# Five stage borders reworked in a fused graph network kernel, and ACT's copy of x moved ahead of the root in the scores

## What was changed

1. The statistics of both batchnorms are read from PSUM rather than from the copy in SBUF, and the bias is added to the mean afterwards. ACT's copy of a hidden tile comes after the statistics of it, and the second layer's last copy after the aggregate.
2. The first four tile steps of the recurrence are visited in the last turns of the graph layers (stages 16 to 19 on PE, 17 to 20 on ACT and DVE), in banks that are free by then.
3. In the scores the first softmax half is loaded after tile 7 has been stored, not after tile 8.
4. After the root of score tiles 0 and 1 ACT does one spare sigmoid.
5. The last output tile is computed, normalized and stored in two halves, with its second half in other banks and its last rows on DVE.
6. In the scores ACT visits `copy_x` ahead of `root`, and DVE `x_low` ahead of `shift2`.
7. Seven semaphores of the setup become counts of one.

```diff
-        def affine(dve, link, mv, aff, gamma, beta, aff_ok):
+        def affine(dve, link, mv, aff, bias, gamma, beta, root_done, aff_ok):
+            link(dve.tensor_tensor(mv[:, :, 0], mv[:, :, 0], bias, ALU.add))
+            dve.wait_ge(root_done, 1)
             link(dve.reciprocal(aff[:, :, 1], aff[:, :, 0]))
...
                 def stats(t, s, j, at):
                     for k in range(2):
-                        dve.wait_ge(hp_done, 2 * t + k + 1)
-                        dve.bn_stats(st1[:, k, t, :], HP[:, k, ds(t * TC, TC)]).then_inc(stat_done, 1)
+                        dve.wait_ge(hid_done, 2 * t + k + 1)
+                        dve.bn_stats(st1[:, k, t, :], pHid[s][k][:, :]).then_inc(stat_done, 1)
...
                 def stats(t, s, j, at):
-                    dve.wait_ge(op_done, t + 1)
-                    dve.bn_stats(st2[:, t, :], tile_of(OP, t)).then_inc(stat_done, 1)
+                    dve.wait_ge(out_done, t + 1)
+                    dve.bn_stats(st2[:, t, :], pOut[s][:, :]).then_inc(stat_done, 1)
...
                 dve.bn_aggr(mv2[:, :], st2[:, :, :]).then_inc(var_done, 1)
-                dve.wait_ge(root_done, 1)
+                keep(NT - 1, (NT - 1) % 2)
+                dve.wait_ge(var_done, 1)
...
+            HEAD_BANKS = (0, None, 2, 3), (4, None, 0, 2), (3, None, 4, 0), (2, None, 3, 4)
+            HEAD = len(HEAD_BANKS)
...
+            def in_head(visit, first):
+
+                def stage(n):
+                    def act_on(t, s, j, at):
+                        if t == 0:
+                            visit(STEPS[n], STEPS[n - 1] if n else None)
+                    return act_on
+                return [(first + n, stage(n)) for n in range(HEAD)]
...
                     if ts.n == 0:
                         pe.wait_ge(lw_split, PARTS)
+                        pe.wait_ge(layers_agl_done, NT)
+                        pe.wait_ge(layers_h1p_done, NT - 1)
+                    elif ts.n == 1:
+                        pe.wait_ge(layers_h1p_done, NT)
                     if ts.pi == 0:
-                        pe.wait_ge(h_low_done, GT if ts.n < GT else NT)
+                        pe.wait_ge(h_low_done, GT if ts.n < HEAD else NT)
...
                 def root(t, s, j, at):
                     n2.root(act, t, s)
+                    if t < 2:
+                        act.activation(spare_gate[:, t:t + 1], eps[:, :], ACT.Sigmoid)
...
+                    if t == NT - 1:
+                        pe.wait_ge(last_y, 1)
+                        rows_of(t, s, range(2)).then_inc(last_o, 1)
+                        pe.wait_ge(y_sb, t + 1)
+                        rows_of(t, s, range(2, TB)).then_inc(o_ps, 1)
+                        return
...
                 def shift3(t, s, j, at):
                     n3.shift(dve, t, s)
+                    if t == NT - 1:
+                        dve.wait_ge(n3.sh_done, t + 1)
+                        dve.wait_ge(o_out[s], 16 * j)
+                        for b in range(2, TB):
+                            dve.tensor_scalar(os_[:, s, b, :], z3[:, s, b, :], n3.rs[:, s, b:b + 1], n3.sh[:, s, b:b + 1],
+                                              ALU.mult, ALU.add).then_inc(last_dve, 1)
...
-                    if t == 8:
+                    if t == 7:
                         load_scores(0)
...
-                in_turns(NT, conv + turn_others + after(LAYERS_AT, layers))
-                (cells,) = cells_pe(pe)
+                cells_head, cells_body = cells_pe(pe)
+                in_turns(NT, conv + turn_others + after(LAYERS_AT, layers + cells_head))
+                (cells,) = cells_body()
...
-                              apply3, high, root, copy_x, leaky, copy_s, copy_y, root3])
+                              apply3, high, copy_x, root, leaky, copy_s, copy_y, root3])
...
-                              once(25, halves[1].subtract, dve), stats3, once(24, halves[1].copy, dve), shift2,
-                              once(23, halves[1].scan, dve), x_low, stats2, weigh, keep_logs])
+                              once(25, halves[1].subtract, dve), stats3, once(24, halves[1].copy, dve), x_low,
+                              shift2, once(23, halves[1].scan, dve), stats2, weigh, keep_logs])
```

More of the change, by code:

```diff
@@ L292, in adj_resnorm_kernel @@
         logs = sb("logs", [P, EC])
+        spare_gate = sb("spare_gate", [P, 2])
         n2, n3 = Norm(top, "n2", eps[:, 0:1]), Norm(top, "n3", eps[:, 0:1])
@@ L438, in adj_resnorm_kernel @@
         early_chain, affine_chain = sem("early_chain"), sem("affine_chain")
-        ident_ok, ones_ok, adjT_sb, vec_ok, hat_ok = (sem(n) for n in ("ident_ok", "ones_ok", "adjT_sb", "vec_ok", "hat_ok"))
+        ident_ok, front_sb = sem("ident_ok"), sem("front_sb")
+        ONES_SB, DIAG_SB, DEG_SB, ADJ_T_SB, SCALED_SB, HAT_T_SB, VEC_SB = range(1, 8)
         mix_done, hid_done, low_done, hp_done, turned_ps, turned_sb, sorted_ps, edges_sb, rank_ok, perm_ok = (
@@ L455, in setup @@
             adj_in, w1_in, vec_in = (sem(n) for n in ("adj_in", "w1_in", "vec_in"))
-            front_ps, norm_ok, deg_ok, deg_root, scaled_ok = (
-                sem(n) for n in ("front_ps", "norm_ok", "deg_ok", "deg_root", "scaled_ok"))
+            front_ps, deg_root = sem("front_ps"), sem("deg_root")
             ADJ_T, COLS, W1_T, HAT_T, VEC = range(1, 6)
@@ L489, in on_pe @@
                 pe.transpose(pA[:, 0:P], A_sb[:, :], ident[:, :]).then_inc(front_ps, 1)
-                pe.wait_ge(norm_ok, 1)
-                pe.wait_ge(ones_ok, 1)
+                pe.wait_ge(front_sb, DIAG_SB)
+                pe.wait_ge(front_sb, ONES_SB)
                 pe.matmul(pL[:, 0:1], A_norm[:, :], ones[:, 0:1], start=True, stop=True).then_inc(front_ps, 1)
@@ L496, in on_pe @@
                 ins.then_inc(front_ps, 1)
-                pe.wait_ge(scaled_ok, 1)
+                pe.wait_ge(front_sb, SCALED_SB)
                 pe.transpose(pA[:, P:2 * P], scaled[:, :], ident[:, :]).then_inc(front_ps, 1)
@@ L503, in on_act @@
             def on_act(act):
-                act.wait_ge(deg_ok, 1)
+                act.wait_ge(front_sb, DEG_SB)
                 act.activation(deg[:, 5:6], deg[:, 4:5], ACT.Sqrt).then_inc(deg_root, 1)
@@ L510, in on_dve @@
                 dve.memset(a_heads[:, :], 0.0)
-                dve.memset(ones[:, :], 1.0).then_inc(ones_ok, 1)
+                dve.memset(ones[:, :], 1.0).then_inc(front_sb, 1)
                 dve.wait_ge(adj_in, 16)
@@ L522, in on_dve @@
                 link(dve.tensor_tensor(deg[:, 3:4], deg[:, 2:3], pL[:, 0:1], ALU.add))
-                dve.reciprocal(deg[:, 4:5], deg[:, 3:4]).then_inc(deg_ok, 1)
+                dve.reciprocal(deg[:, 4:5], deg[:, 3:4]).then_inc(front_sb, 1)
                 dve.wait_ge(front_ps, ADJ_T)
-                dve.tensor_copy(adjT[:, :], pA[:, 0:P]).then_inc(adjT_sb, 1)
+                dve.tensor_copy(adjT[:, :], pA[:, 0:P]).then_inc(front_sb, 1)
                 dve.wait_ge(deg_root, 1)
-                dve.tensor_scalar(scaled[:, :], A_norm[:, :], deg[:, 5:6], None, ALU.mult).then_inc(scaled_ok, 1)
+                dve.tensor_scalar(scaled[:, :], A_norm[:, :], deg[:, 5:6], None, ALU.mult).then_inc(front_sb, 1)
                 dve.wait_ge(front_ps, W1_T)
@@ L602, in mix @@
                     if t == 0:
-                        pe.wait_ge(hat_ok, 1)
+                        pe.wait_ge(front_sb, HAT_T_SB)
                     pe.wait_ge(x_in_a[t % X_SLOTS], 16 * (t // X_SLOTS) + 16)
@@ L615, in hidden @@
                     else:
-                        pe.wait_ge(vec_ok, 1)
+                        pe.wait_ge(front_sb, VEC_SB)
                     for k in range(2):
@@ L651, in copy_hidden @@
                     for k in range(2):
-                        act.wait_ge(hid_done, 2 * t + k + 1)
+                        act.wait_ge(stat_done, 2 * t + k + 1)
                         act.activation(HP[:, k, ds(t * TC, TC)], pHid[s][k][:, :], ACT.Identity,
@@ L661, in vectors @@
                     if t == 3:
-                        dve.wait_ge(vec_ok, 1)
+                        dve.wait_ge(front_sb, VEC_SB)
                         dve.tensor_tensor(lstm_b[:, :], vec[:, V_BIH:V_BHH], vec[:, V_BHH:V_ALL], ALU.add)
@@ L684, in on_dve @@
                     dve.bn_aggr(mv1[:, k, :], st1[:, k, :, :]).then_inc(var_done, 1)
-                dve.wait_ge(root_done, 1)
-                affine(dve, link, mv1, aff1, vec[:, V_G1:V_G1 + 2], vec[:, V_BE1:V_BE1 + 2], aff1_ok)
+                dve.wait_ge(var_done, 2)
+                affine(dve, link, mv1, aff1, vec[:, V_B1:V_B1 + 2], vec[:, V_G1:V_G1 + 2], vec[:, V_BE1:V_BE1 + 2], root_done, aff1_ok)
                 dve.wait_ge(turned_ps, 1)
@@ L809, in copy, with keep @@
                 def copy(t, s, j, at):
+                    if t < NT - 1:
+                        keep(t, s)
+                def keep(t, s):
                     dve.wait_ge(out_done, t + 1)
@@ L828, in count_ends @@
```

(114 more changed lines are left out.)

17 lines of the change are left out of this document (9 added, 8 removed).

## The computation

```python
x = _layernorm(x + _L0_gnn_ref(x, adj, ...))   # batchnorm(relu(batchnorm(A_hat x W1' + b1)) W2' + b2)
x = _layernorm(x + _L1_gnn_ref(x, W, adj, bias))  # three adjacency parts, three weights
x = _layernorm(x + _L2_gnn_ref(x, adj, ...))   # h = relu(adj (x Wg0 + bg0)); h = relu(adj (h Wg1 + bg1));
    # for p in 1..4: an LSTM over windows of p nodes of h; its last state replaces the window's last node
x = _layernorm(x + _L3_gnn_ref(x, ..., src, dst))  # 256 edges, 4 heads:
    # e = a . leaky_relu(q[src] + q[dst]) + log(adj[src, dst]); softmax over the edges of one src;
    # y = sum over edges of attn * v[dst]; y @ W_out.T
```

## Baseline

| what | us |
|---|---|
| median of 3 runs | 631.73 (631.04 to 631.88) |
| the profiled execution's own time | 632.14 |
| its span | 630.3 |
| PE busy | 600.9 (95%) |
| DVE busy | 514.0 (82%) |
| ACT busy | 471.7 (75%) |
| POOL busy | 163.2 (26%) |
| share of PE in the chain that ended last | 83% |
| share of ACT, of DVE in it | 7%, 6% |

### One profiled run, no edit

The page is one execution under the profiler, slowest core; times in us unless marked ns, Lnnn a source line. Parts: engine busy times, 40 slices in busy tenths (PEclk is TensorE's granted clock), DMA queues, the critical chain, the costliest instruction groups (busy, mean ns, idle before and its releaser), DMA issues.

```text
span 630.3 us, 11300 instructions
## 1 busy us (share of the span) xinstructions
PE 600.9 (95%) x3806; PEld 519.4 (82%) x3806; DVE 514.0 (82%) x1443; ACT 471.7 (75%) x870; POOL 163.2 (26%) x259
## 2 busy tenths in 40 slices
PE   7999979999999999999999999999996998999994
PEld 5884469999989986788899899887776887888894
DVE  4997869888578869999898887877889897758995
ACT  3888778888774478888788676666589898856765
POOL 3224429898662000000000000000224765300000
PEclk9999989999999999999999999999998999999998
DMA  5443012111000000000000000000000000001222
GB/s 146 136 119 99 2 42 60 52 51 35 2 2 1 1 1 1 2 0 1 2 1 1 2 1 1 1 2 0 1 1 2 3 6 13 4 14 51 69 68 84
DMA packets 32784, 16.93 MB, mean 27 GB/s; under 512 B 1964, under 2 KB 32728, under 8 KB 32728
## 3 DMA queue, kind: packets, MB, share of 16 engines
q1 hardware_dynamic: 31672, 15.69, 8.7%
q10 hardware_dynamic: 1056, 0.52, 0.3%
HBM read 11.76 MB, written 4.46 MB: 26 GB/s over the span
## 4 chain that ended last, share of the span: by engine, by line
PE 83%; ACT 7%; DVE 6%; issue 2%; DMA 1%; SPq 1%; POOL 0%; ACTq 0%
PE banks L1321 35%; PE banks L966 6%; PE banks L741 4%; PE banks L1634 3%; PE banks L608 3%; PE banks L1516 2%; PE banks L1141 2%; PE banks L1505 2%; PE banks L1647 2%; PE banks L1131 2%; PE banks L1113 2%; PE banks L947 2%; PE banks L948 2%; PE banks L949 2%; ACT G L1331 2%
## 5 line engine op out<-in xcount | busy, mean ns | idle before, releaser
L1331 ACT ACTIVATE G<-banks,lstm_b 128x512 f32<-128x512 f32 (+1 forms) x252 | 152.9, 636 | 49.3 <-PE banks L1321 40.1
L1321 PE MATMUL banks<-T_hi,WT_hi 128*128 128x512 f32 (+1 forms) x252 | 94.8, 376 | 1.2 <-DVE S_lo L1378 0.6
L1321 PE MATMUL banks<-T_lo,WT_hi 128*128 128x512 f32 (+1 forms) x252 | 93.8, 372 | 0.0
L1321 PE MATMUL banks<-T_hi,WT_lo 128*128 128x512 f32 (+1 forms) x252 | 93.8, 372 | 0.0
L1453 POOL TENSOR_TENSOR hs<-T_hi,T_lo 128x512 f32<-128x512 f32 x16 | 21.4, 1339 | 260.3 <-DVE T_lo L1378 252.2
L1370 DVE TENSOR_TENSOR G<-G 128x512 f32<-128x512 f32 (+1 forms) x72 | 46.9, 652 | 15.9 <-ACT G L1337 14.6
L120 DVE BATCH_NORM_STATS2 n_st<-z 128x6 f32<-128x128 f32 x256 | 55.9, 281 | 2.2
L1321 PEld LDWEIGHTS banks<-T_hi,WT_hi 128*128 128x128 f32 x252 | 47.3, 188 | 10.9 <-ACT G L1331 1.1
L1321 PEld LDWEIGHTS banks<-T_hi,WT_lo 128*128 128x128 f32 x252 | 47.5, 188 | 8.3
L1321 PEld LDWEIGHTS banks<-T_lo,WT_hi 128*128 128x128 f32 x252 | 47.4, 188 | 7.2
L1321 PE MATMUL banks<-S_hi,WT_hi 128*128 128x512 f32 (+1 forms) x144 | 51.9, 361 | 0.0
(11 more groups left out here) (248 smaller groups left out, 1569.0 us busy)
## 6 DMA issues: line engine op xcount, KB each, us to landing
xs_c<-in_x_dram SPq DMA_DIRECT2D x16, 256.0 KB, 2.8
out_dram<-os_ SPq DMA_DIRECT2D x16, 256.0 KB, 2.3
xs_a<-in_x_dram SPq DMA_DIRECT2D x14, 256.0 KB, 2.9
Wn<-in_L_gnn_Wih_dram SPq DMA_DIRECT2D x4, 256.0 KB, 3.6
score_rows<-sT SPq DMA_DIRECT2D x64, 4.0 KB
Wn<-in_L_gnn_Whh_dram SPq DMA_DIRECT2D x3, 256.0 KB, 5.0
xs_a<-in_x_dram ACTq DMA_DIRECT2D x2, 256.0 KB, 4.0
eT<-score_rows SPq DMA_DIRECT2D x2, 128.0 KB, 2.0
```

What stands on the lines that cost most here:

```text
L1321: ins = pe.matmul(cols(ts.banks[g], ts), w, h, start=(i == 0), stop=(i == len(parts) - 1))
L1331: act.activation(cols(G[:, ts.slot, g, :], ts), cols(ts.banks[g], ts), ACT.Tanh if g == G_ else ACT.Sigmoid, bias=lstm_b[:, 4 * ts.pi + g: ...
```

## Timing with the edit

New time over old: 1.0174, so slower.

The changed kernel takes 643.37 us (median, 642.87 to 644.02). Against the runs of the kernel before beside it, the ratio is 1.0174, with a 95% interval of 1.014 to 1.0209: it is slower by 1.7%, where 1.4% faster was forecast. Its profiled span is 641.1 us against 630.3, 10.8 us more.

What follows compares the result with a forecast made beforehand. PE was taken to bound the kernel almost everywhere, with gains only at stage borders: 4 + 2.5 + 2 + 0.7 + 0.5 = 9.7 us, taken as 9, giving 622.7 us, range 619.5 to 626.5.

Steps and rivals of the forecast that it cites:

- five terms: Gains at stage borders: recurrence start 4 us, softmax load 2.5, last output tile 2, batchnorm statistics 0.7, entering the scores 0.5.
- the forecast 0.5: First batchnorm's border: statistics from PSUM drop the copy ahead of the last sums, gaining 0.5 us.
- The recurrence's ramp: Between graph layers and recurrence: moving four tile steps under the layers' last turns hides an ACT-bound ramp, gaining 4 us.
- Entering the scores: Scores' start: x's low part ahead of reciprocal and shift, and the sigmoid table loaded in spare ACT time, gain 0.5 us.
- steady rounds of the scores: Steady scores: the chain is PE alone, so the new order neither helps nor hurts there.
- single path to slower: Scores: root and shift come late, 16 rounds grow 1 us each, DVE overfull in woven turns; 639 us; slower had chance 0.03.
- The softmax load: Scores: first softmax load queued one tile sooner, about 4.5 us; PE gets back its 2.5 us wait for the scan.
- The split last tile: Kernel's end: two halves overlap copy, product and sums (about 1.2 us), share last rows (0.7), smaller stores (0.2): 2 us.
- The second batchnorm's border: Second batchnorm: statistics from PSUM drop a 0.76 us copy, most returning as the postponed copy beside the root; 0.2 us left.

Runs made afterwards that it cites:

- the two kernels that had the clock at its full level there: Changed kernel with the hidden layer's part undone, 632.77 us; and it with that part, the woven tile steps and the spare sigmoids undone, 630.75 us.
- the two kernels with 17.8 and 17.9 us: The changed kernel itself, 643.37 us (17.8); and it with the hidden layer's part and the woven tile steps undone, 630.77 us (17.9).

## Looking back

### Why the prediction was wrong

The forecast was 622.7 us, in a range up to 626.5; measured were 643.37.

The prediction summed small gains at the borders between stages. Three of its five terms failed, and the first of them decides the outcome.

**The main cause: a loop in the hidden layer.** The prediction priced reading the first batchnorm's statistics from PSUM only at the border, as 0.5 us won behind the last tile. It put the 16 rounds ahead of that border at nothing and never followed the new order through them. In a round ACT copies the tile that PE has mixed by the adjacency matrix, DVE computes its low part (what the copy's rounding left over), PE makes the hidden tile of two banks from both, and ACT copies these. To read a bank first on DVE and then on ACT, the change makes ACT's copy of a hidden tile wait for the statistics. ACT works in program order, so while it waits it also holds back its copy of the next mixed tile; DVE takes that tile's low part only behind the copy, and the next statistics only behind the low part. The round became low part 0.69, first statistics 0.61, two copies about 1.2, copy of the mixed tile 0.58, with short gaps 3.12 us, where PE's own work needs 2.29. ACT's square root behind the first batchnorm's statistics came 10.3 us later, and the span grew by 10.8. With this part undone and all else of the change kept the kernel took 632.77 us beside 634.45 of the kernel before; put alone into the kernel before it made 645.17 us beside the same 634.45. With statistics still from PSUM and all waits kept, but ACT's copies of the hidden tiles visited one turn later in its list, it took 632.22 us beside 634.45, and rounds were 2.29 us again. So neither PSUM nor sharing a bank was slow; the place of the wait in ACT's program was. What the border itself gives can be read there too: that root came at 48.8 us, and at 49.0 with the part undone, so 0.2 us of the forecast 0.5.

DVE and ACT do have to take turns on the bank. The Trainium skill, "PSUM — Partial Sum Buffer", section "PSUM bank collisions raise a hardware error", says the hardware does not arbitrate between two engines on one bank and the same 32 partitions and raises an error instead, for two reads as well. No run here shows a collision; all kernels order the two reads.

**The recurrence's ramp did not exist.** The prediction took 4 us from the start of the recurrence, where the chain of the kernel before showed ACT and DVE between 228.15 and 243.54 us, and read it as PE starving. It set 45 matmuls of five tile steps, 12.2 us, against those 15.4. In fact PE ran 63 gate products, of seven tile steps, back to back in that stretch, mostly one every 0.233 us from 227.90 to 243.1, and the window from 230 to 240 us is 10.00 us busy. The chain shows what released the next thing in line, not that other engines rest. There was no starving to hide. The Trainium skill, "TensorE: Matmul & The Clock Gate", section "Wait — 56ns, not 53.3ns?", gives 215.7 ns from one 512-column matmul to the next at 2.4 GHz; the 233 ns of this trace, at the full granted clock, is 8% above it. Visiting four tile steps in the graph layers' last turns only put DVE's cell work there: the low part of the layers' last tile, for which the fifth tile step waits, ended 3.1 us after the start of the layers' last matmul instead of 1.6, with DVE's cell work of a tile step ahead of it, and PE waited 2.9 us once, 0.5 before. Visiting the four steps behind the layers again, in a kernel without the hidden layer's loop, moved 632.77 to 630.77 us: a cost of about 2 us where 4 were to be won.

**Entering the scores was slower, not 0.5 us faster.** The prediction gave 0.5 us to the low part of x's place ahead of reciprocal and shift (0.10 and 0.16 us in the chain before) and to the early table load, and did not ask what comes later instead. Putting back the old order of ACT and DVE in the scores, with the loop and the four woven tile steps already undone, moved the first score row product from 493.1 to 491.3 us and the time from 0.9956 to 0.9926 of the kernel before's; the intervals overlap, so about 2 us is the likely size and not a settled one. The traces give more: from the start of the gates' last matmul to the first score row product it is 16.6 us with the new order in the two kernels that had the clock at its full level there, and 15.7 with the old order. Shift now comes behind the low part, and GpSimd's four rows (1.75 us) wait for the shift; the last of PE's four products on these rows waits for them, so that from PE's first product on the low part to the first score row it is 3.8 us instead of 3.4. What makes up the rest is not traced. In the two kernels with 17.8 and 17.9 us the granted clock also fell to 1.2 GHz on full PE work; why it did there and not in the others stays open. The prediction's steady rounds of the scores were right: 4.47 us of PE in both kernels. Its single path to slower, score rounds that grow by 1 us each to a total of 639 us, did not occur (DVE overfull in the woven turns, which it named beside them, did); that 639 lies near the measured 643.37 is chance. The spare sigmoids changed nothing that can be measured (630.77 with them, 630.75 without, on two occasions).

**The softmax load came as forecast, in the old order.** The prediction took 2.5 us from loading the first softmax half one tile sooner. From the first score row product to the first product that turns the softmax rows, the kernel before takes 42.7 us, and the changed kernel with its three costly parts (the loop, the woven tile steps, the new order in the scores) undone takes 40.2: the 2.5 us that PE had waited for the scan behind the load, and no such wait is left. With the new order it is 40.8, and PE still waits 0.5 us for the scan. The load was not put back alone.

**The split last tile came nearly as forecast.** From the end of the last product that combines the attention's rows to the end of the span it was 630.3 - 621.18 = 9.1 us, and with the three costly parts undone it is 626.5 - 619.17 = 7.3: 1.8 us, forecast 2. But each round of the output ahead of it grew. Before, the output product took 0.90 us in the chain, now it takes 1.02, and the way from the first to the last combining product grew from 61.9 to 62.9 us. The change swapped PE's two waits ahead of that product; no run isolates whether that is the cause.

**The second batchnorm's border** was forecast at 0.2 us, a copy of 0.76 us dropped ahead of the last sums and mostly paid back beside the root. From the first root to the second it was 31.96 us and is 31.86, so 0.1 us shows there. The rest went another way than forecast: in the changed kernel ACT's two copies of a turned weight (0.90 us) now end last ahead of the root.

**Taken together**, without its three costly parts the change measures 629.33 us beside 634.05, a real gain of 0.7%. That the 4.7 us equal the forecast for load, last tile and second border is partly luck: the traced spans differ by 630.3 - 626.5 = 3.8 us, and the pieces read above are 2.5 + 1.8 + 0.1, less the 1.0 of the output's rounds. The loop outweighs the gain more than twice.

### What to carry to other kernels

When an engine's work is put behind another engine's, write down the loop through both programs for one steady round, with everything that stands behind the new wait in program order, and compare its sum with the round of the engine that sets the pace. A wait that costs nothing at a border can cost its share in every round before it; moving the waiting stage one turn later in its engine's list can open the loop. And before a chain that runs through other engines is read as idle time of the busiest one, count that engine's instructions in the stretch.

### What the runs showed of the hardware

Statistics of a 128x512 tile took about 0.69 us on DVE whether read from SBUF (median 0.694) or from PSUM (0.684). The placement of TensorE's low clock differed between near-identical kernels entering the scores: the granted clock from 480 to 485 us was 0.54 with the old order, 0.77 with the new one, and 1.00 with the new one without the spare sigmoids; in the changed kernel with only the hidden layer's part undone, spare sigmoids included, it was 1.00 from 465 to 510 us, so the sigmoids do not decide it. Half speed cost where it fell on full PE stretches: the products of the scores' gather took 1.71 us instead of 0.94 in the changed kernel at 503.09 us.
